# Routed expert rows in 71 blocks instead of 72: the last routed tile holds one block of 128 rows

**Trace summary.** One profiled execution on the slowest core, in us unless ns is written; L12 is line 12 of the kernel. 1 busy time (PEld: TensorE's weight loads), 2 busy tenths in 40 slices (PEclk: granted clock), 3 DMA queues, 4 the chain that ended last, 5 costly groups with the idle time before them and its releaser, 6 DMA issues.

```text
span 759.3 us, 17494 instructions
## 1 busy us (share of the span) xinstructions
PE 697.4 (92%) x6065; PEld 611.3 (81%) x6065; DVE 379.8 (50%) x871; ACT 439.5 (58%) x782; POOL 272.8 (36%) x320
## 2 busy tenths in 40 slices
PE   5988889885999994999999999999999999999986
PEld 4867777764898983788888888888888888877865
DVE  4457888776855552443333333333333333333597
ACT  2167888863887872555555555555555555554532
POOL 1000356634673754233344333443334443321100
PEclk9899999999999997999999999999999999999999
DMA  9503254324779330323322223232233322211596
GB/s 281 198 1 111 78 163 124 126 70 125 76 109 152 34 65 3 77 57 77 78 78 78 77 71 82 74 83 73 76 77 77 81 73 76 78 43 51 146 341 227
DMA packets 101352, 75.30 MB, mean 99 GB/s; under 512 B 63255, under 2 KB 93976, under 8 KB 101272
## 3 DMA queue, kind: packets, MB, share of 16 engines
q1 hardware_dynamic: 82856, 39.53, 22.3%
q0 software_dynamic: 8960, 18.92, 8.4%
q10 hardware_dynamic: 9456, 15.73, 8.2%
HBM read 42.62 MB, written 17.90 MB: 80 GB/s over the span
## 4 chain that ended last, share of the span: by engine, by line
PE 55%; issue 16%; POOL 14%; DVE 8%; DMA 3%; ACT 3%; SPq 1%; POOLq 0%; ACTq 0%; DVEq 0%
PE bank L764 26%; PE bank L780 25%; POOL slot_rows L498 9%; DVE xres L1424 4%; POOL wts L482 3%; POOL wts L487 2%; DVE work L1460 1%; PE bank L621 1%; ACT wts L962 1%; POOL wts L489 1%; DMA wts<-in_L_xattn_Wo_dram 1%; PE bank L609 1%; DMA rout<-expert_rows 1%; DVE work L1163 1%; ACT work L945 0%
## 5 line engine op out<-in xcount | busy, mean ns | idle before, releaser
L764 PE MATMUL bank<-work,wts 128*128 128x256 f16 (+1 forms) x2688 | 317.9, 268 | 8.9 <-DMA work<-ln_rows 5.0
L780 PE MATMUL bank<-wts,work 128*128 (+1 forms) x2496 | 310.0, 274 | 12.4 <-DVE xres L1436 9.5
L764 PEld LDWEIGHTS bank<-work,wts 128*128 (+1 forms) x2688 | 252.2, 99 | 42.6 <-DMA work<-ln_rows 5.6
L1019 ACT ACTIVATE work<-bank,tab 128x512 f32<-128x512 f32 (+1 forms) x224 | 145.1, 655 | 243.3 <-PE bank L764 236.1
L780 PEld LDWEIGHTS bank<-wts,work 128*128 128x128 f16 x2496 | 243.9, 98 | 45.5 <-issue 11.3
L1460 DVE SCALAR_TENSOR_TENSOR work<-work,tab 128x512 f16<-128x512 f32 x192 | 144.7, 753 | 212.7 <-ACT work L1024 212.5
L532 POOL DMA_INDIRECT expert_rows<-stage,yrow x72 | 78.6, 1092 | 233.9 <-DVE stage L1450 183.4
L1024 ACT ACTIVATE work<-work,tab 128x512 f16<-128x512 f32 (+1 forms) x224 | 153.2, 690 | 6.7
L498 POOL DMA_INDIRECT slot_rows<-tokf,slot_u x64 | 66.5, 1040 | 49.3 <-issue 36.5
L525 POOL DMA_INDIRECT stage<-ln_rows,tok x72 | 70.1, 973 | 31.1 <-issue 21.3
L1154 DVE SCALAR_TENSOR_TENSOR wts<-bank,wscale,wts 128x512 f16<-128x512 f32 x72 | 53.5, 748 | 21.5 <-ACT wts L962 21.1
(11 more groups left out here) (205 smaller groups left out, 461.1 us busy)
## 6 DMA issues: line engine op xcount, KB each, us to landing
stage<-in_L_ffn_experts_w_dram ACTq DMA_DIRECT2D x6, 1024.0 KB
rout<-in_L_ffn_experts_w_dram ACTq DMA_DIRECT2D x5, 1024.0 KB, 5.2
xres<-in_x_dram SPq DMA_DIRECT2D x4, 1024.0 KB, 10.0
wts<-in_L_ffn_experts_w_dram ACTq DMA_DIRECT2D x4, 1024.0 KB, 5.5
ln_rows<-wts SPq DMA_DIRECT2D x32, 128.0 KB, 1.7
rout<-expert_rows SPq DMA_DIRECT2D x16, 256.0 KB, 4.9
stage<-expert_rows SPq DMA_DIRECT2D x16, 256.0 KB, 6.0
out_dram<-xres SPq DMA_DIRECT2D x16, 256.0 KB, 5.2
```

Source lines behind the costliest of these rows:

```text
L764: last = pe.matmul(pH[g][:, r * R + at:r * R + at + w], w1_part(part, sw, k, c * P, P), xT[tau % 2][:, sx, k, at:at + w], start=first, sto ...
L780: last = pe.matmul(pY[:, h * D:(h + 1) * D], hring[:, g, sh, r * R + h * P:r * R + (h + 1) * P], w2_part(off[h] if isinstance(off, tuple) ...
L1019: halves(tau, lambda o_, i_, q, c: act.activation(o_, i_, ACT.Silu, scale=tab[:, q, c:c + 1]), sring[:, g % 2, :], pH[g][:, :], 0).then_in ...
```

**Old kernel.**

| what | value |
|---|---|
| time, median of 3 | 765.88 us (761.64, 765.88, 765.96) |
| profiled execution | 761.07 us, span of the core 759.3 us |
| granted TensorE clock, mean | 0.979 of full speed |
| TensorE matmul busy | 697.4 us (92%) |
| TensorE weight load busy | 611.3 us (81%) |
| VectorE busy | 379.8 us (50%) |
| ScalarE busy | 439.5 us (58%) |
| GpSimd busy | 272.8 us (36%) |
| output scatters, L532 | 72, 1092 ns each |

**Reference program.**

```python
def _L0_ffn_ref(x, shared_w1, shared_w2, experts_w1, experts_w2, gate_w):
    # D_MODEL = 256, N_EXPERTS = 8, TOP_K = 2, HIDDEN = 1024
    T = B * S                                     # 4096 tokens
    x_flat = x.reshape(T, D)
    shared = jnp.einsum('td,dh->th', x_flat, shared_w1.T)
    shared = jnp.einsum('th,hd->td', jax.nn.silu(shared), shared_w2.T)
    gate_logits = x_flat @ gate_w.T
    top_k_gates, top_k_idx = jax.lax.top_k(gate_logits, TOP_K)
    top_k_gates = jax.nn.softmax(top_k_gates, axis=1)
    gates = gates.at[jnp.arange(T)[:, None], top_k_idx].set(top_k_gates)
    h = jnp.einsum('td,ehd->teh', x_flat, experts_w1)
    expert_out = jnp.einsum('teh,edh->ted', jax.nn.silu(h), experts_w2)
    selected = jnp.einsum('ted,te->td', expert_out, gates)
    return (shared + selected).reshape(B, S, D)
x = x + _L0_xattn_ref(ctx_1024, ctx_1024, _layernorm(x), ...)
x = x + _L0_ffn_ref(_layernorm(x), ...)
```

**Modification.** The most blocks that the routed rows can need is 71 (2 x 4096 rows and eight experts' remainders of up to 127). The kernel had 72 because it counted in whole tiles. Now there are 71: tiles 12 to 43 remain plain, 44 to 46 are mixed, and tile 47 holds one block. Eight experts may each have an odd block, and 44 to 47 hold seven, so the eighth may fall into the second block of tile 43, whose first block is then empty; tile 43 therefore reads its expert from its second block. For tile 47 every engine handles one block alone: one gather, one transpose, 12 instead of 24 first products and 6 instead of 12 second products in each of its four beats, activations, splits and scaling on half the columns, one scatter, and one weight offset read by TensorE instead of two.

```diff
-    HALVES = 2 * ROUTED
+    HALVES = GRAINS
     SINGLE0 = HALVES - E
-    assert HALVES >= GRAINS and 2 * PURE == SINGLE0 and SH1 % 2 == 0 and ROUTED % 2 == 0
+    assert HALVES == 2 * ROUTED - 1 and 2 * PURE == SINGLE0 + 1 and SH1 % 2 == 0 and ROUTED % 2 == 0
...
+        LAST = SH1 + ROUTED - 1
+
+        def grain(tau):
+            j = tau - SH1
+            return 2 * j + 1 if j == PURE - 1 else 2 * j
+
         def column(tau):
-            return 2 * (tau - SH1) + 1 if SH1 <= tau < SH1 + ROUTED else 0
+            return grain(tau) + 1 if SH1 <= tau < SH1 + ROUTED else 0
         def mixed(tau):
-            return SH1 + PURE <= tau < SH1 + ROUTED
+            return SH1 + PURE <= tau < LAST
+
+        def parts(tau):
+            return (0,) if tau == LAST else (0, 1)
+
+        def landed(tau, per):
+            whole = per * (tau // 2 + 1)
+            return whole - per // 2 if tau >= LAST and (tau - LAST) % 2 == 0 else whole
...
-                for h in range(2):
+                for h in parts(tau):
                     sp.dma_start_transpose(half(tau % 2, h), xg[:, j % 2, h, :]).then_inc(xt_in[tau % 2], 16)
...
-                for h in range(2):
+                for h in parts(SH1 + j):
                     pool.indirect_dma_start(xg[:, j % 2, h, :], None, rows_dram,
...
-                for h in range(2):
+                for h in parts(SH1 + j):
                     pool.indirect_dma_start(y_dram, bass.IndirectOffsetOnAxis(yrow[:, 2 * j + h:2 * j + h + 1], 0),
...
                     for sw, sh in ((0, 0), (0, 1), (1, 0)):
-                        for h in range(2):
+                        for h in parts(tau):
                             first = g == 0 and r == 0 and sw == 0 and sh == 0
...
-            def spans(off):
+            def spans(tau, off):
+                if tau == LAST:
+                    return ((0, P, off),)
...
                 if not mixed(tau):
-                    return pe.value_load(woff[0:1, 2 * (tau - SH1):2 * (tau - SH1) + 1], min_val=0, max_val=E * SLOT)
+                    return pe.value_load(woff[0:1, grain(tau):grain(tau) + 1], min_val=0, max_val=E * SLOT)
...
             def halves(tau, f, o_, i_, q):
+                if tau == LAST:
+                    return f(by_half(o_, 0), by_half(i_, 0), q, column(tau))
...
+                elif tau == LAST:
+                    last = dve.tensor_scalar(to[:, 0:D], pY[:, 0:D], tab[:, 2, c:c + 1], None, ALU.mult)
...
-                if not mixed(tau):
+                if tau == LAST:
+                    last = dve.scalar_tensor_tensor(out=by_half(hring[:, g, 1, :], 0),
+                                                    in0=by_half(sring[:, g % 2, :], 0),
+                                                    scalar=tab[:, 1, c:c + 1], in1=by_half(hring[:, g, 0, :], 0),
+                                                    op0=ALU.mult, op1=ALU.subtract)
```

More of the change, by code:

```diff
@@ L392, in rows_gathered @@
                 sp.wait_ge(sm["h_ps"], BANKS * (tau - 1))
-                sp.wait_ge(rows_in[j % 2], 32 * (j // 2 + 1))
-                for h in range(2):
+                sp.wait_ge(rows_in[j % 2], 32 * (j // 2) + 16 * len(parts(tau)))
+                for h in parts(tau):
                     sp.dma_start_transpose(half(tau % 2, h), xg[:, j % 2, h, :]).then_inc(xt_in[tau % 2], 16)
@@ L434, in store_result @@
                              xres[:, i:i + 2, :]).then_inc(sm["out_st"], 16)
-            for u in range(2):
-                sp.wait_ge(y_st[u], 32 * (ROUTED // 2))
+            sp.wait_ge(y_st[0], 32 * (ROUTED // 2))
+            sp.wait_ge(y_st[1], 32 * (ROUTED // 2) - 16)
             for i in range(NT):
@@ L754, in up @@
                 if g == 0:
-                    pe.wait_ge(xt_in[tau % 2], 32 * (tau // 2 + 1))
+                    pe.wait_ge(xt_in[tau % 2], landed(tau, 32))
                 if tau > 0:
@@ L759, in up @@
                     c = g * CB + r
-                    for at, w, part in spans(off):
+                    for at, w, part in spans(tau, off):
                         first = True
@@ L1458, in hidden_low @@
                 c = column(tau)
-                if not mixed(tau):
+                if tau == LAST:
[3 more added lines that the diff above has]
+                                                    op0=ALU.mult, op1=ALU.subtract)
+                elif not mixed(tau):
                     last = dve.scalar_tensor_tensor(out=hring[:, g, 1, :], in0=sring[:, g % 2, :],
```

**Forecast.** The prediction took TensorE to bound the kernel where the change acts, with the end hanging on VectorE; 7.4 + 0.6 - 0.2 = 7.8 us off 765.88 us gave 758.0 us, range 753.5 to 761.0 us.

**After the run.** The kernel now needs 0.8% less time.

| | before | after |
|---|---|---|
| median time | 765.35 us (761.64 to 781.05) | 759.33 us (754.50 to 773.40) |
| profiled execution, span | 761.07 us, 759.3 us | 760.77 us, 759.0 us |
| mean granted TensorE clock | 0.979 | 0.977 |
| instructions | 17494 | 17283 |

The ratio after to before is 0.992, with a 95% interval of 0.9898 to 0.9942: 6.1 us less (4.4 to 7.8 us). The two profiled executions are 0.3 us apart, so here two spans set side by side would have told of no gain at all.

A forecast was written before the change was run, and what follows sets the result against it.

The forecast's parts named there:

- Half the products of tile 47 on the chain: Tile 47, TensorE: halving first and second products in four beats, 4 x (0.93 + 0.67), takes 6.4 us off.
- The new wait for the output bank: Tile 47's first bank: its second product waits for VectorE's scaling of tile 46's output; 0.1 to 0.3 us may show.
- The saved offset: Start of tile 47: with one weight offset to read, TensorE's 0.96 us wait should go, making 7.4 us in all.
- like a plain tile: Start of tile 47: reading one offset as a plain tile does, it should lose the whole 0.96 us wait.
- The last tiles: From tile 49: VectorE's expert-row additions start at a beat of tile 49, so they move with TensorE's chain.
- the extra: Tile 49: expert-row loads about 1.5 us earlier remove VectorE's 0.59 us wait, counted as 0.6 us.
- the chances for over 1% and under 1%: Whole kernel: faster by over 1% given 0.50, within 1% given 0.47.
- The other side: Tail: loads, stores and additions shift into a worse order, gain lost, about 769 us; slower by over 1% given 0.03.

**Why the prediction was right.**

The main cause of the gain is the matmul work taken from tile 47, where TensorE sets the pace. With the change the kernel took 759.33 us instead of 765.35 us, ratio 0.992 (0.9898 to 0.9942), and from the first mixed tile (44) to the end the traces take 105.3 us instead of 112.0 to 112.5 us. With the new block layout and tile 47 at full width again it took 765.46 us against 765.41 us before; with the old layout and one block in tile 47 the ratio was 0.992, that of the whole change; with a second tile cut to one block it was 0.9858 (0.9774 to 0.9942). The work of ScalarE and VectorE in tile 47 was halved in all these kernels together with the products. That the products count rests on the trace before: TensorE waits for neither engine in tile 47.

- **Half the products of tile 47 on the chain: right.** The forecast took half of four beats of 3.19 us, 6.4 us, less 0.1 to 0.3 us for the output bank, so 6.2 us in the sum. From tile 47 to tile 49 the traces go from 23.56 to 17.28 us, 6.28 us less. That the two agree so well is partly luck, since two misses cancel. The first products gave 4.13 us instead of 3.72 us: before they take 2.15 us in the first beat and 1.86 to 1.88 us in the others, after 1.02 us and 0.84 to 0.90 us. The second products gave 2.64 us, against 2.68 us. The wait for the bank took 0.49 us back instead of 0.2 us.
- **The new wait for the output bank: right in kind, twice the size.** The first product that used to hide VectorE's scaling of tile 46's output takes half as long, and 0.49 us shows. VectorE's instruction pair takes 0.88 us, as read; left out were the 0.25 us from its end (699.67 us) to TensorE's next product (699.92 us).
- **The saved offset: mis-sized.** The wait of 0.96 us at the start of tile 47, put down to reading two weight offsets, was to vanish with one offset instead of two. It fell to 0.33 us; tile 44 to 47 is 0.7 us shorter. The step that failed is "like a plain tile": a plain tile shows no such wait in the trace before, but this one-block tile does, in all of its traces (0.28 to 0.48 us). The number of offsets is not all of it. Tile 44 reads two offsets as well, behind a plain tile, and none of the eight traces shows a wait there; every such wait at a tile's start stands behind a mixed or one-block tile. No run changed the offsets alone, so the cause stays open.
- **The last tiles: right that they pass the gain on, wrong by 0.6 us in the extra.** The additions start 3.7 us behind the start of tile 49 before and after, and with two one-block tiles as well, so they move with TensorE. Loads of the expert rows are issued 1.8 us ahead of tile 49 (709.50 against 711.31 us) where they were 0.1 us behind it: 1.9 us earlier, 1.5 us forecast. But the wait of VectorE for them that this was to save, 0.59 us in the one trace, is not a fixed cost. That trace lost 0.7 us by it, since TensorE's first wait for VectorE behind the start of tile 49 is 1.26 us there and 0.58 us after; in two more traces of the kernel before the additions start without it, and TensorE's wait is 0.58 us too. From tile 49 to the end it takes 47.7 us after and 47.3 to 47.9 us before, no difference. The additions keep VectorE busy from tile 49 on, and TensorE's later waits for it are the same in all these kernels (3.67 us, then 2.00 us, once 2.11 us).
- **Sum and time.** Forecast 7.8 us and 758.0 us; the traces give 7.0 us (mean of three before, 112.3, less mean of two after, 105.3), the timed runs 6.1 us (4.4 to 7.8) and 759.33 us. That the chances for over 1% and under 1% were nearly even was fair: the gain came out at 0.8%.
- **The other side did not come.** The rival was that the last tiles would shift into a worse order and give the gain back, about 769 us. No trace shows it.

What made the two profiled spans equal is the part ahead of the change. In three traces of one and the same kernel before, tile 44 starts at 646.8, 647.4 and 654.4 us; in two of the kernel after at 653.7 and 649.8 us. The spread of one program, 7.7 us (654.44 less 646.78), is larger than the gain. The earliest trace has one wait of TensorE for transposed rows, of 5.0 us; the latest has the same one and another of 9.41 us, more than the whole spread. Why the transfers come late in some executions and not in others was not tried. A small cost of the layout in the early part, under 0.5%, is not excluded by the timed runs, and nothing in the traces shows one.

The clock differs too. In the last tile, after the same wait of 2.00 us for VectorE, TensorE in the kernel after falls to its lower level (1.2 GHz) for a while: its granted clock between 747 and 752 us is 0.66 on average, against 1.00 before, and twelve second products take 2.42 us, then twelve first ones 2.24 us, instead of 1.47 us. The stretch of the last tile after (us, busy time of each engine with its instructions, then granted clock, DMA share, GB/s):

```profile
746.00:759.00 13.00, 8.38 (x60) 6.65 (x60) 8.31 (x16) 2.11 (x3) 0.00 (x0) 0.82 0.33 115
```

and before:

```profile
746.00:759.00 13.00, 6.95 (x60) 5.62 (x60) 8.92 (x18) 2.81 (x4) 0.00 (x0) 0.96 0.49 169
```

This is not the change either: the third trace of the kernel before has the slow matmuls there as well (12 second products in 2.65 us), and its second trace not. Where they are slow, tile 49 to the end takes 47.7 us in both kernels; in the second trace before, where they are not, 47.3 us. So the clock is worth about 0.4 us here. By the Trainium skill, "TensorE: Matmul & The Clock Gate", section "Part 1: The HAM clock gate (the "warmup" mystery)", the number of slow matmuls at a kernel's start changes from run to run. The traces show the like in the last tile, with 1.47 us and 2.65 us for the same twelve products of the same program.

**What to carry to other kernels.**

Where one engine runs without gaps, a piece of work taken from it is worth its cadence, the time from one start to the next (here 1.86 us for 24 products of 128 columns). Read the cadence in the very tile that is changed: 24 such products took 1.34 us in the first mixed tile. A tail bound by another engine passed the gain on here, since that engine's work starts with a beat of the first. Cut two traces at the same work before you compare spans: here the spans differed by 0.3 us and the stretch from the change on by 7.2 us, repeatable to 0.5 us. When an instruction is halved, look at what it used to hide: the bank's release showed 0.49 us that had been covered; and do not count a small wait on a transfer from one trace, since a second trace may not have it.

**What the runs showed of the hardware that was not expected.**

The same program starts tile 44 up to 7.7 us apart (646.8 to 654.4 us), while from there to the end its executions agree within 0.5 us. Where TensorE read one weight offset at the start of a one-block tile it idled 0.28 to 0.48 us, and 0.92 to 0.96 us where it read two at the start of a mixed tile behind another mixed tile. One offset ahead of a plain tile showed nothing, and two ahead of tile 44, which follows a plain tile, showed nothing either. In that tile 24 first products of 128 columns also ran in 1.34 us (649.75 to 651.09), against 1.86 us three tiles later; whether both have one cause was not tried.
